# Folds turned by a transposing transfer instead of TensorE, with statistics, row sums and the LoRA scale moved to ScalarE

## Chip, core and metric

The kernel runs on one core of one Trainium2 chip. The metric is the device time of one execution in microseconds (us). TensorE (PE in the rows) multiplies matrices, VectorE (DVE), ScalarE (ACT) and GpSimd (POOL) work on tiles, and SyncE (SP) issues most of the transfers. Each engine runs its own instructions in order and waits on semaphores for the others.

## What is computed

The reference, cut to what matters (constants filled in):

```python
K = einsum('chn,hnl->chl', Wc, exp(dt_Lambda[..., None] * pos)).real        # (64, 128, 1024)
h = K
# attention by autocorrelation, per row of 1024
x = layernorm(h);  f = rfft(x);  corr = irfft(f * conj(f))
weights, delay = top_k(corr, 6);  p = softmax(weights)
h = h + sum_k p[k] * x[(l + delay[k]) % 1024]
# linear layer with eight LoRA experts, chosen by the mean over the 128 rows of one tile
y = layernorm(h)
coeffs = softmax((mean(y, axis=1) @ Wq.T) @ lora_keys.T / sqrt(128))
h = h + y @ W_org.T + einsum('be,bser,ero->bso', coeffs, y @ lora_down, lora_up)
```

## The kernel before

There are 64 tiles of 128 rows by 1024. A first part (up to about 275 us) computes K for all of them and writes it to `k_rows` in memory. Then `tower` runs one step for each tile, written as a software pipeline: step i works on tiles i+3 down to i-1 at once. A hardware loop holds two steps, and each engine has its instructions of a step in an order written out by hand. `upto(engine, name, r, u, off)` makes an engine wait until the event `name` has happened for tile i+off; `has(r, u, off)` is true when that tile exists.

**What happens to a tile.** SyncE loads its row block into `kt` (L736) and later, twice side by side, copies it to `k_twice` (L752), from which rolled rows can be gathered. VectorE takes mean and variance of `kt` (`stats`, L914 to L921), GpSimd makes the scale (L796, L798), ScalarE writes the normalized rows `xn` (L859). The rows are folded: VectorE makes `evn` and two quarters of `fo` (L1027 to L1034), GpSimd makes `odd` and the other two (L802, L814, L815). TensorE turns `fo` in eight 128x128 transposes into `tr` (L1117), ScalarE copies that to the f16 high part of `foT` (L838), VectorE makes the low part (L978). The forward product `fe` (24 matmuls, L1103) is squared by ScalarE (`sq`, L868), GpSimd adds the two halves (`pw`, L808), TensorE turns `pw` (4 transposes), and `pT` high and low (L876, L930) feed the backward product (12 matmuls, L1111). VectorE finds the correlation's greatest values and their places (`cb`, L1039 to L1067), GpSimd issues five gathers from `k_twice` into `gb` (L790), ScalarE starts the sum from a copy of the row block, `kb` (L851), and VectorE adds the five gathered tiles (L1009) to get `x2`.

**The second half.** VectorE takes the statistics of `x2`, ScalarE writes `x2n` (L886), TensorE turns it in eight transposes into `tr`, ScalarE copies `tr` to the high part of `xT` (L896), VectorE makes the low part (L1049) and sums `tr` over the rows (`xsum`, L942), from which come the scores `sc` (L946, L949) and a small product `mean` (L1141), whose softmax gives the experts' weights. TensorE multiplies `xT` with the down matrices (24 matmuls of 512 columns into `hps`, L1079), VectorE scales that to `hs` (L991), TensorE turns `hs` (4 transposes), ScalarE and VectorE make `hT`; the base product (48 matmuls, L1086) and the up product (24 matmuls, L1094) add into `acc`, and VectorE adds `acc` to `x2` (L938).

Every f32 operand of a product is split into a high and a low f16 part, and three of the four partial products are computed; so each chunk is three passes. `tr` is one PSUM buffer of two banks for all transposes. TensorE's order in a step is in the excerpt of the next section but one.

Of the kernel before, what the change touches and what calls it, by code (L numbers as in the profile page):

```python
# [8 lines left out]
F16 = mybir.dt.float16  # L9
# [6 lines left out]
P = 128  # L16
# [26 lines left out]
GATHERS = 5  # L43

# [545 lines left out]
def tower(nc, v):  # L590
# [8 lines left out]
    with ExitStack() as ctx:  # L599
# [3 lines left out]
        def sem(name):  # L603
            return ctx.enter_context(nc.semaphore(name))

        u16 = sb("u16", [P, 2, RC, L], F16)
        kt = sb("kt", [P, 2, L])
# [4 lines left out]
        fo = sb("fo", [P, 2, 4, Q])  # L612
# [6 lines left out]
        gb = sb("gb", [P, GATHERS, L])  # L619
        x2 = sb("x2", [P, 2, L])  # L620
# [8 lines left out]
        ex8 = sb("ex8", [P, E])  # L629
        soft = sb("soft", [P, 4])  # L630
        st = sb("st", [P, 12])
        mv = sb("mv", [P, 2])
# [8 lines left out]
        m8 = sb("m8", [P, 8])  # L641
        i8 = sb("i8", [P, 8], U32)
        lag = sb("lag", [P, GATHERS], U32)
        mir = sb("mir", [P, 3])
        own = sb("own", [P, 2])
        notown = sb("notown", [P, 2])
        keep = sb("keep", [P, 4])
        idx = sb("idx", [P, GATHERS], U32)
        rowbase = sb("rowbase", [P, 1], U32)
        val = sb("val", [P, 6])  # L650
        nv0 = sb("nv0", [P, 1])
        e6 = sb("e6", [P, 6])
        wsum = sb("wsum", [P, 1])
# [13 lines left out]
        down_loaded = sem("down_loaded")  # L667

# [4 lines left out]
        names = ("stats1 rstd1 norm1 xn_ready fold_even even_folded fold_odd1 fold_odd t1_done foT_hi foT_lo f_done sq_done "  # L673
                 "p_ready t2_done pT_hi pT_lo i_done o_copied corr_done vals_ready wexp_done "
                 "wf_ready acc0_done x2_ready stats2 rstd2 norm2 x2n_ready t3_done xT_hi xT_lo xsum_ready down_done sc_ready "
                 "mean_done smax_done sexp_done hs_ready h_tr hT_hi hT_lo base_done acc_done out_ready").split()
        S = {n: sem(n) for n in names}
        gathered = [sem(f"gathered{s}") for s in range(GATHERS)]
        down_st = gb[:, 0:RC, :].rearrange("p a b -> p (a b)").rearrange("p (c o) -> p c o", c=IC)
# [21 lines left out]
        def upto(eng, name, r, u, off, per=1):  # L701

            sm = S[name]
            if isinstance(r, int):
                if 2 * r + u + off >= 0:
                    eng.wait_ge(sm, per * (2 * r + u + off + 1))
            else:
                eng.wait_ge(sm, r * (2 * per) + per * (u + off + 1))
# [9 lines left out]

        @block.sync
        def _(sp):  # L720
# [3 lines left out]
            def step(r, u):  # L724
                t4, t3, t2, tm = ((u + o) % 2 for o in (4, 3, 2, -1))
                row4, row2, rowm = (number(r, 2 * H, (u + o) * H) for o in (4, 2, -1))
# [3 lines left out]
                gone_need = number(r, 2, u + 2)  # L730
                if has(r, u, 4):
# [8 lines left out]
                if has(r, u, 2):  # L740

                    if has(r, u, 1):
                        sp.wait_ge(S["acc0_done"], gone_need)
                    sp.dma_start(kb[:, :], k_rows[bass.ds(row2, H), :]).then_inc(base_loaded[t2], 16)
                if has(r, u, 3):

                    for copy in range(2):
# [4 lines left out]
                        sp.dma_start(copies[t3][copy], kt[:, t3]).then_inc(doubled[t3], 16)  # L752

# [3 lines left out]
            sp.dma_start(down_st, down.rearrange("(c p) o -> p c o", p=P)).then_inc(down_loaded, 16)  # L757
            step(-2, 1)
            sp.dma_start(half[:, :, :], w_chunks[:, WH:IC]).then_inc(half_loaded, 16)
            step(-1, 0)  # L760
            step(-1, 1)

            sp.wait_ge(w_lo, 1)
            sp.dma_start(half[:, :, :], up.rearrange("(c p) o -> p c o", p=P)).then_inc(half_loaded, 16)
# [6 lines left out]
        def _(pool):  # L771
# [4 lines left out]
            pool.wait_ge(const_ready, 3)  # L776

            def step(r, u):
                if has(r, u, 1):


                    if at(r, u, -1):
# [433 lines left out]
```

## Time and profile before

| | us |
|---|---|
| median of 3 runs | 2171.18 (2170.71 to 2171.68) |
| the profiled execution | 2169.25 |
| its span, first to last instruction | 2167.4 |
| TensorE busy | 1928.2 (89%) |
| VectorE busy | 1853.5 (86%) |
| GpSimd busy | 828.6 (38%) |
| ScalarE busy | 796.6 (37%) |

Busy times are sums of instruction lengths; an engine can also be held between instructions, and the matmuls' ends are modelled so that one row overlaps the next. Start times are firmer than lengths: the distance between two starts is what an instruction occupies of its queue. Over 32 of the 40 slices of the span TensorE is 90% busy or more; the first part of the kernel and the first steps of the pipeline lie before.

### The profile page before, as it was taken

What the parts mean: (1) busy time and instruction counts of PE and PEld (TensorE: products, weight loads), DVE (VectorE), ACT (ScalarE), POOL (GpSimd) and SP (SyncE); (2) the same over time, 40 slices, a digit from 0 to 9 for tenths busy, and PEclk for the clock granted to TensorE, in tenths of its full rate; (3) what the DMA queues carried; (4) which work ended last, traced back from release to release, by engine and by line L of the source; (5) the groups of instructions that cost most, each with busy time, mean ns of one, the idle gap of its engine ahead of it and who ended that gap; (6) DMA issues with size and microseconds to landing.
All of it is one profiled execution on the core that took longest, in us unless ns stands there. A gap on an engine that the chain in (4) does not pass through costs nothing.

```text
span 2167.4 us, 32865 instructions
## 1 busy us (share of the span) xinstructions
PE 1928.2 (89%) x10644; PEld 1115.5 (51%) x10644; DVE 1853.5 (86%) x3587; ACT 796.6 (37%) x1435; POOL 828.6 (38%) x913
## 2 busy tenths in 40 slices
PE   0467537999999999999999999999999999999998
PEld 0455423555555555555555555555555555555553
DVE  8999758888888888888888888888888888888874
ACT  6699832332333323333233332233323333233321
POOL 3000042444444444444444444444444444444431
PEclk9999858999999999999999999999999999999999
DMA  5277764555555545555555545555555555555542
GB/s 217 86 217 230 208 237 165 185 190 188 174 194 192 173 177 177 181 194 191 187 174 194 188 168 181 180 183 194 184 185 183 194 186 170 180 180 185 184 156 78
DMA packets 120071, 394.80 MB, mean 182 GB/s; under 512 B 12272, under 2 KB 12656, under 8 KB 119920
## 3 DMA queue, kind: packets, MB, share of 16 engines
q1 hardware_dynamic: 73968, 226.73, 29.3%
q0 software_dynamic: 46080, 167.79, 24.2%
q8 instruction: 11, 0.18, 0.0%
q14 instruction: 12, 0.10, 0.0%
HBM read 260.25 MB, written 134.22 MB: 182 GB/s over the span
## 4 chain that ended last, share of the span: by engine, by line
PE 31%; DVE 28%; DVEq 11%; issue 6%; POOL 5%; ACT 4%; DMA 2%; POOLq 0%; ACTq 0%
DVE x L1009 11%; PE acc L1086 11%; PE hps L1079 7%; PE acc L1094 4%; PE fe L1103 4%; PE tr L1117 3%; POOL pw L808 3%; DVEq L1011 2%; DVE st L914 2%; DVE x L938 2%; DVEq L916 2%; DMA gb<-k_twice,idx 2%; DVEq L1052 2%; DVE foT L978 2%; PE fe L1111 2%
## 5 line engine op out<-in xcount | busy, mean ns | idle before, releaser
L1086 PE MATMUL acc<-w,xT 128*128 128x512 f16 x3072 | 693.8, 379 | 0.0
L1009 DVE SCALAR_TENSOR_TENSOR x<-gb,wfac,x 128x1024 f32<-128x1024 f32 x320 | 521.3, 1629 | 27.8 <-DMA gb<-k_twice,idx 14.0
L1086 PEld LDWEIGHTS acc<-w,xT 128*128 128x128 f16 x3072 | 301.0, 99 | 320.0
L790 POOL DMA_INDIRECT gb<-k_twice,idx x320 | 307.8, 962 | 154.2 <-issue 154.2
L1094 PE MATMUL acc<-u,hT 128*128 128x512 f16 x1536 | 352.2, 379 | 1.9 <-DVE u L1022 1.0
L1079 PE MATMUL hps<-d,xT 128*128 128x512 f16 x1536 | 344.7, 381 | 9.9 <-DVE xT L1049 9.9
L1079 PEld LDWEIGHTS hps<-d,xT 128*128 128x128 f16 x1536 | 145.7, 98 | 204.0 <-DVE xT L1049 33.5
L1094 PEld LDWEIGHTS acc<-u,hT 128*128 128x128 f16 x1536 | 149.9, 98 | 156.6 <-DVE hT L926 1.4
L886 ACT ACTIVATE x2n<-x,n 128x1024 f32<-128x1024 f32 x64 | 79.4, 1240 | 382.2 <-POOL n L820 382.2
L582 PE MATMUL ps_k<-wav,wp 128*128 128x256 f32 x512 | 130.6, 419 | 77.9 <-DVE wp L566 77.9
L1103 PE MATMUL fe<-fwd,foT 128*128 128x256 f16 x1536 | 181.5, 276 | 10.4 <-DVE foT L978 9.7
L787 POOL TENSOR_TENSOR idx<-lag,rowbase 128x5 uint32<-128x5 uint32 x64 | 12.3, 193 | 448.3 <-DVEq L1067 448.3
L1103 PEld LDWEIGHTS fe<-fwd,foT 128*128 128x128 f16 x1536 | 149.3, 99 | 50.6 <-issue 14.6
L838 ACT ACTIVATE foT<-tr 128x1024 f16<-128x1024 f32 x64 | 65.5, 1023 | 271.2 <-PE tr L1117 271.2
L582 PEld LDWEIGHTS ps_k<-wav,wp 128*128 128x128 f32 x512 | 107.2, 212 | 101.0 <-ACT kst L522 54.0
L808 POOL TENSOR_TENSOR pw<-sq 128x512 f32<-128x512 f32 x64 | 113.3, 1771 | 78.9 <-ACT sq L868 78.9
L802 POOL TENSOR_TENSOR odd<-xn 128x511 f32<-128x511 f32 x64 | 98.9, 1545 | 99.4 <-ACT xn L859 99.4
L818 POOL TENSOR_TENSOR n<-c,mhalf 128x1 f32<-128x1 f32 x64 | 35.2, 550 | 250.3 <-DVEq L921 250.3
L531 ACT ACTIVATE pr<-wb,s2b 128x64 f32<-128x64 f32 x512 | 123.8, 335 | 14.8 <-DVE s2b L548 14.8
L814 POOL TENSOR_TENSOR fo<-odd 128x256 f32<-128x256 f32 x64 | 107.3, 1677 | 0.1
L938 DVE SCALAR_TENSOR_TENSOR x<-acc,scale,x 128x1024 f32<-128x1024 f32 x64 | 82.1, 1284 | 27.9 <-issue 16.2
L1111 PE MATMUL fe<-inv,pT 128*128 128x258 f16 x768 | 97.8, 277 | 8.5 <-DVE pT L930 8.5
(186 smaller groups left out, 2609.0 us busy)
## 6 DMA issues: line engine op xcount, KB each, us to landing
k_twice<-kt SPq DMA_DIRECT2D x128, 512.0 KB, 3.5
k_rows<-kst SPq DMA_DIRECT2D x64, 512.0 KB, 6.4
kt<-k_rows SPq DMA_DIRECT2D x64, 512.0 KB, 3.2
kb<-k_rows SPq DMA_DIRECT2D x64, 512.0 KB, 6.4
out<-x SPq DMA_DIRECT2D x64, 512.0 KB, 3.3
gb<-k_twice,idx POOLq DMA_INDIRECT x320, 7.2
wa<-in_w_re SPq DMA_DIRECT2D x16, 256.0 KB, 2.8
wb<-in_w_im SPq DMA_DIRECT2D x16, 256.0 KB, 3.0
```

Of the source, the lines that this page charges most:

```text
L531: last = nc.scalar.activation(pr[:, u, j, k], wb[:, u, j], ACT.Copy, scale=s2b[:, u, j, k:k + 1])
L582: last = nc.tensor.matmul(ps[:, j, q * PART:(q + 1) * PART], wp[:, u, j, 2 * q:2 * q + 2].rearrange("p a c -> p (a c)"), wav[:, u, j], sta ...
L790: G.indirect_dma_start(gb[:, s], None, twice[(u + 1) % 2], bass.IndirectOffsetOnAxis(ap=idx[:, s:s + 1], axis=0)).then_inc(gathered[s], 16)
L808: G.tensor_tensor(pw[:, :], sq[:, 0], sq[:, 1], ALU.add).then_inc(S["p_ready"], 1)
L814: G.tensor_tensor(fo[:, a, 2], lo, hi, ALU.subtract).then_inc(S["fold_odd"], 1)
L938: stt(x2[:, t], acc[:, :, :].rearrange("p a b -> p (a b)"), scale[:, 3:4], x2[:, t], ALU.mult, ALU.add).then_inc(S["out_ready"], 1)
L1009: last = stt(x2[:, t], gb[:, s], wf[:, t, s:s + 1], x2[:, t], ALU.mult, ALU.add)
L1079: m = mm(hps[:, :], x[:, a, c], d16[:, b, c], start=first, stop=last)
L1086: m = mm(acc[:, o], x[:, a, c], w16[:, b, c, o * 512:(o + 1) * 512], start=c == 0 and (a, b) == (0, 0), stop=False, skip_group_check=True)
L1094: m = mm(acc[:, o], hT[:, a, c], u16[:, b, c, o * 512:(o + 1) * 512], start=False, stop=c == RC - 1 and a == 1, skip_group_check=True)
L1103: m = mm(fe[:, part // 2, (part % 2) * Q:(part % 2 + 1) * Q], foT[:, a, 2 * part + c], fwd[:, b, 2 * part + c], start=c == 0 and (a, b) == ...
L1111: m = mm(fe[:, part, 0:MS], pT[:, a, 2 * part + c], inv[:, b, 2 * part + c], start=c == 0 and (a, b) == (0, 0), stop=c == 1 and a == 1)
```

## The change

**The turning of `fo`.** ScalarE now makes the f16 high part `fh[:, 0]` from `fo` itself and VectorE the low part `fh[:, 1]`, both ahead of the turn. SyncE then issues one transposing transfer from `fh` to `foT` (512 KB), a step ahead of the forward product that uses it. The eight transposes of `fo`, and the two PSUM reads behind them, are gone; `fo` is now a single buffer.

**TensorE's order.** The forward product stands right behind the down product, `mean` stands ahead of the down product and not behind it, the base product is cut into chunks 0-1, 2-3 and 4-7, and `pw` is turned ahead of `hs`.

**Moves to ScalarE.** The statistics of `kt` are two passes with accumulated sums and two small instructions (`rows`). `xT` high is written in eight pieces of 128 columns, each of which also accumulates its column of `xsum`. `hs` is made in eight pieces of 64 columns, scaled by `coef`.

**Moves to and on VectorE.** `pw` is added there and not on GpSimd. The sums of the gathered tiles go into `part_sum`; four of them stand ahead of `pw`, the fifth behind `pT`. Scores are made right behind `xT`'s low part, which is made in two halves. The places of the greatest values are worked out with predicated copies, so that GpSimd needs no addition before it issues the gathers, which it now does at the end of a step and not at the start of the next one. SyncE loads `kb` a step earlier.

**Start.** The rest of the base weights (`half`) is loaded ahead of the second `kt`; the up matrices get their own buffer and are split in step -2, not in step 0.

The core of the diff:

```diff
@@ SyncE
+                if has(r, u, 3):
+                    sp.wait_ge(S["fold_lo"], fold_need)
+                    sp.dma_start(foT[:, :, :, :].rearrange("p a c h -> p (a c) h"),
+                                 fh[:, :, :].rearrange("p a f -> p (a f)"), transpose=True).then_inc(S["fold_turned"], 16)
@@ ScalarE
+            def rows(r, u, off):
+                a = (u + off) % 2
+                dma_upto(act, k_loaded, r, u, off)
+                A(swept[:, :], kt[:, a], ACT.Copy, accum_out=rows1[:, 0:1]).then_inc(S["row_sum"], 1)
+                upto(act, "row_sum", r, u, off)
+                A(c1[:, a, 1:2], rows1[:, 0:1], ACT.Copy, scale=-1.0 / L).then_inc(S["mean1"], 1)
+                upto(act, "mean1", r, u, off)
+                A(swept[:, :], kt[:, a], ACT.Square, bias=c1[:, a, 1:2], accum_out=rows1[:, 1:2])\
+                    .then_inc(S["row_squares"], 1)
...
+                    upto(act, "fold_turned", r, u, 2, 16)
+                    upto(act, "fold_odd", r, u, 3, 2)
+                    upto(act, "even_folded", r, u, 3)
+                    A(fh[:, 0], fo[:, :, :].rearrange("p a b -> p (a b)"), ACT.Copy).then_inc(S["fold_hi"], 1)
...
+                    for e in range(E):
+                        last = A(hs[:, e * R:(e + 1) * R], hps[:, e * R:(e + 1) * R], ACT.Copy, scale=coef[:, e:e + 1])
+                    last.then_inc(S["hs_ready"], 1)
...
-                    A(xT[:, t, 0].rearrange("p c h -> p (c h)"), tr[:, :, :].rearrange("p a b -> p (a b)"), ACT.Copy)\
-                        .then_inc(S["xT_hi"], 1)
+                    for b in range(2):
+                        for c in range(4 * b, 4 * b + 4):
+                            last = A(xT[:, t, 0, c], tr[:, b, (c % 4) * P:(c % 4 + 1) * P], ACT.Copy,
+                                     accum_out=xsum[:, c:c + 1])
+                        last.then_inc(S["xT_hi"], 1)
@@ VectorE
-                    V.tensor_reduce(xsum[:, :], tr[:, :, :].rearrange("p a (c h) -> p (a c) h", h=P), axis=AX, op=ALU.add)\
-                        .then_inc(S["xsum_ready"], 1)
+                    upto(dve, "t2_done", r, u, 1)
+                    upto(dve, "sq_done", r, u, 2)
+                    V.tensor_tensor(pw[:, :], sq[:, 0], sq[:, 1], ALU.add).then_inc(S["p_ready"], 1)
@@ TensorE
+                    upto(pe, "sc_ready", r, u, 0)
+                    mm(mean[:, :], mean_of[:, :], sc[:, :], start=True, stop=True).then_inc(S["mean_done"], 1)
+                    upto(pe, "xT_lo", r, u, 0, 2)
                     down_product(x).then_inc(S["down_done"], 1)
-                    transposes(tr_flat, fo[:, a].rearrange("p a b -> p (a b)"), 8).then_inc(S["t1_done"], 1)
```

TensorE's queue in a step of the loop, before (`fo`, `hs`, `pw` and `x2n` are turned into `tr`; `mean` is the product of the scores):

```order
L1079 MATMUL hps<-d,xT 128x512 x24
L708 REGISTER_ALU x2
L1117 MATMUL tr<-ident,fo 128x128 x8
L1141 MATMUL mean<-sc,mean_of 128x8
L1086 MATMUL acc<-w,xT 128x512 x18
L1103 MATMUL fe<-fwd,foT 128x256 x24
L1086 MATMUL acc<-w,xT 128x512 x12
L1117 MATMUL tr<-ident,hs 128x128 x4
L1117 MATMUL tr<-ident,pw 128x128 x4
```

And now, from the transposes of `x2n` on to the same place:

```order
L1146 MATMUL tr<-ident,x2n 128x128 x8
L1123 MATMUL acc<-u,hT 128x512 x12
L1159 MATMUL mean<-sc,mean_of 128x8
L712 REGISTER_ALU
L1108 MATMUL hps<-d,xT 128x512 x24
L712 REGISTER_ALU
L1132 MATMUL fe<-fwd,foT 128x256 x24
L1115 MATMUL acc<-w,xT 128x512 x12
L712 REGISTER_ALU
L1146 MATMUL tr<-ident,pw 128x128 x4
L1146 MATMUL tr<-ident,hs 128x128 x4
```

The transposes of `fo` are gone, `mean` has moved from behind the down product to its front, and 12 base matmuls stand between the forward product and the transposes of `pw`.

VectorE's queue at the turn of a step, now (`xT` is the low part, `sc` the scores, `soft` belongs to the softmax of `mean`):

```order
L1072 COPY wfac<-nk 128x1
L712 REGISTER_ALU
L1089 TENSOR_TENSOR xT<-tr,xT 128x512
L712 REGISTER_ALU
L1089 TENSOR_TENSOR xT<-tr,xT 128x512
L1092 TENSOR_TENSOR xkq<-kq,xsum 128x64
L1096 TENSOR_REDUCE sc<-xkq 128x8
```

Before, the low part was one instruction of 1024 columns, and the scores followed only in the next step, behind the addition to `x2` and the sum over `tr`.

ScalarE's queue in the first half of a step, now:

```order
L930 ACTIVATE xT,xsum<-tr 128x128 x8
L712 REGISTER_ALU
L939 ACTIVATE part_sum<-kb,wfac 128x1024
L861 ACTIVATE xn<-kt,n 128x1024
L865 ACTIVATE ex,soft<-mean,soft 128x8
L712 REGISTER_ALU x2
L872 ACTIVATE fh<-fo 128x1024
L879 ACTIVATE hs<-hps,coef 128x64 x8
L885 ACTIVATE sq<-fe 128x1024
```

Before, the squares `sq` stood directly behind `xn`; now the high part of the folds and the eight pieces of `hs` stand between them.

## Rows read from the trace of the kernel before

**Rows 1.** Windows view: stretch, length, busy us (count) per engine, clock, DMA share, GB/s.

```profile
1000.00:1500.00 500.00, 487.82 (x2771) 273.08 (x2769) 436.88 (x939) 154.53 (x229) 220.68 (x247) 1.00 0.53 183
```

**Rows 2.** Timeline, TensorE, down products of tiles 1 and 63: start, us, instruction.

```profile
374.24 5.35 PE L1079 MATMUL hps<-d,xT 128*128 128x512 f16 x24 [2.45 <-DVE xT L1049]
...
2141.49 5.35 PE L1079 MATMUL hps<-d,xT 128*128 128x512 f16 x24
```

**Rows 3.** Timeline, TensorE, one tile from its down product to the next.

```profile
1545.27 5.35 PE L1079 MATMUL hps<-d,xT 128*128 128x512 f16 x24
1550.46 1.04 PE L1117 MATMUL tr<-ident,fo 128*128 128x128 f32 x8
1551.33 0.29 PE L1141 MATMUL mean<-sc,mean_of 128*128 128x8 f32 x2
1551.47 4.04 PE L1086 MATMUL acc<-w,xT 128*128 128x512 f16 x18
1555.54 2.79 PE L1103 MATMUL fe<-fwd,foT 128*128 128x256 f16 x24
1558.17 2.75 PE L1086 MATMUL acc<-w,xT 128*128 128x512 f16 x12
1560.76 0.60 PE L1117 MATMUL tr<-ident,hs 128*128 128x128 f32 x4
...
1566.84 2.75 PE L1094 MATMUL acc<-u,hT 128*128 128x512 f16 x12
1570.41 1.09 PE L1117 MATMUL tr<-ident,x2n 128*128 128x128 f32 x8 [0.81 <-ACT x2n L886]
1571.34 2.75 PE L1094 MATMUL acc<-u,hT 128*128 128x512 f16 x12
1574.25 2.12 PE L1079 MATMUL hps<-d,xT 128*128 128x512 f16 x9 [0.16 <-DVE xT L1049]
```

**Rows 4.** Timeline, last tile: from the transposes of `x2n` towards the down product.

```profile
2138.89 2.75 PE L1094 MATMUL acc<-u,hT 128*128 128x512 f16 x12
2139.15 1.02 ACT L896 ACTIVATE xT<-tr 128x1024 f16<-128x1024 f32 x1 [1.24 <-PE tr L1117]
2140.20 1.23 DVE L1049 TENSOR_TENSOR xT<-tr,xT 128x1024 f16<-128x1024 f32 x1 [4.53 <-ACT xT L896]
```

**Rows 5.** Timeline, VectorE, the scores of one tile.

```profile
1007.45 0.27 DVE L946 TENSOR_TENSOR xkq<-kq,xsum 128x64 f32<-128x64 f32 x1
...
1007.79 0.22 DVE L949 TENSOR_REDUCE sc<-xkq 128x8 f32<-128x64 f32 x1
```

**Rows 6.** Lines by form, ScalarE: shapes, count, busy us, mean ns, idle before.

```profile
L531 ACT ACTIVATE pr<-wb,s2b 128x64 f32<-128x64 f32 x512 | 123.8, 335 | 14.8 <-DVE s2b L548 14.8
...
L859 ACT ACTIVATE xn<-kt,n 128x1024 f32<-128x1024 f32 x64 | 79.1, 1236 | 24.8 <-POOL n L798 24.7
...
L896 ACT ACTIVATE xT<-tr 128x1024 f16<-128x1024 f32 x64 | 65.5, 1023 | 77.9 <-PE tr L1117 77.9
...
L890 ACT ACTIVATE osb<-fe 128x257 f32<-128x257 f32 x64 | 23.4, 365 | 0.0
...
L843 ACT ACTIVATION_READ_ACCUMULATOR ex<-mean,soft 128x1 f32 x64 | 12.4, 193 | 0.0
```

**Rows 7.** The page's groups: VectorE's sums, GpSimd's two folds and its addition.

```profile
L1009 DVE SCALAR_TENSOR_TENSOR x<-gb,wfac,x 128x1024 f32<-128x1024 f32 x320 | 521.3, 1629 | 27.8 <-DMA gb<-k_twice,idx 14.0
...
L808 POOL TENSOR_TENSOR pw<-sq 128x512 f32<-128x512 f32 x64 | 113.3, 1771 | 78.9 <-ACT sq L868 78.9
L802 POOL TENSOR_TENSOR odd<-xn 128x511 f32<-128x511 f32 x64 | 98.9, 1545 | 99.4 <-ACT xn L859 99.4
...
L814 POOL TENSOR_TENSOR fo<-odd 128x256 f32<-128x256 f32 x64 | 107.3, 1677 | 0.1
```

**Rows 8.** The page's DMA issues: KB each, median us to landing.

```profile
k_twice<-kt SPq DMA_DIRECT2D x128, 512.0 KB, 3.5
...
gb<-k_twice,idx POOLq DMA_INDIRECT x320, 7.2
...
half<-in_w_org SPq DMA_DIRECT2D x2, 2048.0 KB, 15.4
```

**Rows 9.** Timeline, VectorE, first steps: tile 1's statistics, up matrices' low part.

```profile
287.05 0.69 DVE L914 BATCH_NORM_STATS2 st<-kt 128x6 f32<-128x512 f32 x1 [0.94 <-DMA kt<-k_rows]
...
364.10 4.87 DVE L1022 SCALAR_TENSOR_TENSOR u<-half,scale,u 128x1024 f16<-128x1024 f32 x4
```

More of the change, by code:

```diff
@@ L43 @@
 GATHERS = 5
+MIRRORED = 3
 GROW, SIGN, PHASE, SHIFT = range(4)
@@ L606, in tower @@
         u16 = sb("u16", [P, 2, RC, L], F16)
+        up_st = sb("up_st", [P, RC, L])
         kt = sb("kt", [P, 2, L])
@@ L619, in tower @@
         gb = sb("gb", [P, GATHERS, L])
+        part_sum = sb("part_sum", [P, L])
         x2 = sb("x2", [P, 2, L])
@@ L699, in has, with upto @@
             return not isinstance(r, int) or 0 <= 2 * r + u + off < NT
-        def upto(eng, name, r, u, off, per=1):
+        def upto(eng, name, r, u, off, per=1, short=0):
             sm = S[name]
@@ L820, in step @@
                     G.tensor_tensor(n2[:, 1:2], c2[:, 1:2], n2[:, 0:1], ALU.mult).then_inc(S["norm2"], 1)
+                if has(r, u, 4):
+                    scale1(r, u, 4)
+                if has(r, u, 2):
+                    if at(r, u, -2):
+                        pool.wait_ge(down_lo, 1)
+                    dma_upto(pool, doubled, r, u, 2, 32)
+                    upto(pool, "x2_ready", r, u, 1)
+                    upto(pool, "vals_ready", r, u, 2)
+                    pool.sem_inc(may_gather, 1)
+                    for s in range(GATHERS):
+                        G.indirect_dma_start(gb[:, s], None, twice[u % 2],
+                                             bass.IndirectOffsetOnAxis(ap=lag[:, s:s + 1], axis=0)).then_inc(gathered[s], 16)
             steps(pool, step)
@@ L1012, in step @@
-                    last.then_inc(S["x2_ready"], 1)
-                if not has(r, u, 1):
-                    low_parts(r, u)
+                    for s in range(0, 4):
+                        gather_sum(r, u, s)
+                if has(r, u, 2):
+                    upto(dve, "t2_done", r, u, 1)
+                    upto(dve, "sq_done", r, u, 2)
+                    V.tensor_tensor(pw[:, :], sq[:, 0], sq[:, 1], ALU.add).then_inc(S["p_ready"], 1)
+                    V.tensor_copy(nk[:, :], n1[:, u % 2]).then_inc(S["kept1"], 1)
@@ L1015, in step @@
+                if has(r, u, 1):
+                    gather_sum(r, u, 4)
+                if has(r, u, 0):
+                    upto(dve, "hT_hi", r, u, 0)
+                    V.tensor_tensor(hT[:, 1].rearrange("p c h -> p (c h)"), tr[:, 1],
+                                    hT[:, 0].rearrange("p c h -> p (c h)"), ALU.subtract).then_inc(S["hT_lo"], 1)
                 if has(r, u, 1):
@@ new lines, in step @@
+                    for b in range(2):
+                        upto(dve, "xT_hi", r, u, 1, 2, 1 - b)
+                        V.tensor_tensor(xT[:, t, 1, 4 * b:4 * b + 4].rearrange("p c h -> p (c h)"), tr[:, b],
+                                        xT[:, t, 0, 4 * b:4 * b + 4].rearrange("p c h -> p (c h)"), ALU.subtract)\
+                            .then_inc(S["xT_lo"], 1)
+                    V.tensor_tensor(xkq[:, :, :], kq[:, :, :].rearrange("p c e -> p e c"),
+                                    xsum[:, :].unsqueeze(1).broadcast_to([P, E, IC]), ALU.mult)
@@ L1068, in _ @@
+                    dve.drain()
+                    upto(dve, "mean_done", r, u, 0)
+                    V.tensor_reduce(sc[:, :], xkq[:, :, :], axis=AX, op=ALU.add).then_inc(S["sc_ready"], 1)
             steps(dve, step)
```

405 lines of the change are left out of this document (184 added, 221 removed).

## The prediction, made before the changed kernel was run

> **What bounds the kernel now.** I read four views. First the windows view of the steady stretch [rows 1]: in 500 us TensorE's rows add up to 487.8, VectorE's to 436.9, ScalarE's only to 154.5 and GpSimd's to 220.7, and the granted clock is 1.00, the upper level of 2.4 GHz. So two engines are near full and two have room. Busy sums overlap, though, so I then read starts in the timeline. The down products of tiles 1 and 63 start at 374.24 and 2141.49 [rows 2]: 62 periods of 28.50 us. Inside one period [rows 3], 28.98 us long, the reader is to look for distances larger than the work. A block of 12 base or up matmuls takes 2.60 (1558.17 to 1560.76; the block ahead of the last down product takes the same, [rows 2, 4]). By that measure there is 0.97 of idle before the transposes of `x2n`, 0.31 before the down product, and 0.18 in front of the forward product (18 matmuls should take 3.89 and the next block starts after 4.07). What is left is work: 28.98 - 0.97 - 0.31 - 0.18 = **27.5 us a tile**. TensorE is the bound, with about 1 us of waiting per tile on top, and those waits are for products of VectorE's full queue.
>
> Third, the way from the transposes of `x2n` to the down product that needs them [rows 4], since a pipeline that is TensorE-bound can only lose where TensorE has too little of other work. When the transposes are done the up product starts (2138.89); ScalarE starts on `tr` 0.26 later, takes 1.02, VectorE starts 0.03 later, takes 1.23, and the down product starts 0.06 after that, at 2141.49 [rows 2]. The way is 2.60 long, and the 12 up matmuls beside it last 2.60: here the cover is just enough, with nothing to spare.
>
> **The change, part by part.** *Transposes of `fo` gone.* They hold TensorE from 1550.46 to 1551.33 [rows 3]: 0.87 us a tile. All else TensorE does is only put in another order, so its work becomes 27.52 - 0.87 = 26.65 us.
>
> *The sum over rows on ScalarE, and `mean` ahead of the down product.* This lengthens exactly the way that had nothing to spare. ScalarE now writes `xT` in eight pieces, each with a read of its accumulator. No row shows such a piece. A copy from PSUM of 1024 columns takes 1023 ns and one of 257 takes 365 [rows 6], 0.86 ns a column, so 128 columns take 0.255. Short instructions overlap: the 512 of L531 last 335 ns each but have 123.8 us together, 242 a piece, so 93 ns overlap. The read of an accumulator is 193 ns. If both overlap so, a piece is 0.255 - 0.093 + 0.193 - 0.093 = 0.26 us; if the read is hidden wholly it is 0.16; if neither overlaps, 0.45. I take 0.26, since the overlap is seen for short instructions in a row, and the ends stay for the range. Eight are 2.1, plus the last one's end 0.1: 2.2 in place of 1.02. VectorE does the first half beside them; the second half starts 0.03 behind and costs half of 1.23, 0.62. Then the scores: 0.34 from the start of `xkq` to the start of the reduction, which takes 0.22 [rows 5]. Then 0.06 to TensorE and 0.14 of `mean` (1551.33 to 1551.47). The way is 0.26 + 2.2 + 0.03 + 0.62 + 0.34 + 0.22 + 0.06 + 0.14 = 3.87, against 2.60 of up product and the 0.14 of `mean` itself: **1.13 us of idle a tile** in front of the down product (0.33 with pieces of 0.16, 2.65 with 0.45). TensorE's clock should not fall for it: before the product at 374.24 it was idle 2.45 us [rows 2] and the 24 matmuls still took 5.35, as in the steady stretch [rows 3].
>
> *The squares' way to `pw`.* Behind the forward product stand 12 base matmuls, 2.60 us, then the transposes of `pw`. Counting from the start of the down product: forward ends at 5.19 + 2.63 = 7.8, so `pw` is due at 10.4. ScalarE ended `xT` some 1.3 before that start, then `part_sum` and `xn`, 1.24 each [rows 6], end near 1.1. GpSimd's folds then take 1.55, 1.68 and 1.2 to 1.7 (L815 is not among the rows; I use L814's 1.68 for its top) [rows 7] and end at 5.5 to 6.0. Behind them on ScalarE: `fh` high, 1.05, the eight pieces of `hs`, at 0.20 to 0.24 each (64 columns, the pitch of L531 and less for PSUM) 1.7 to 2.0, and the squares, 1.02. VectorE's `pw` follows, 0.69 for 512 columns as half of L1049 and a little, so it is ready at 10.1 to 10.9. VectorE itself is free for it if its four sums, started near 3.3, end by then: they cost 1.63 on average in the trace [rows 7], with GpSimd's `pw` (1.77 a tile) beside them, which is now gone; 6.5 gives 9.8. So the wait in front of the transposes of `pw` is 0 to 0.5; I take 0.2.
>
> *What is hidden.* VectorE loses the first statistics, the sum over `tr` and `hs` and gains `pw`; it then has a few us a tile free, all in front of `xT`'s low part, so the wait for `x2n` (0.97 in [rows 3]) goes. ScalarE's two passes for the statistics (about 3.4 us in front of `x2n`) end near 19.5 of a period of 28 and `x2n` near 20.8, while its transposes are due at 23.0: cover 2 us. The gathers are issued from about 21 on; at 7.2 us each to landing [rows 8] the first lands about 1 us into the next step and is used at 3.3. If that cover goes, each us late is a us a tile. On SyncE the doubling and `kb` now stand behind the new transfer; they are needed half a period later.
>
> *The transposing transfer.* No row shows one. It is issued when the low part of `fh` is made, near 11.8, and needed by ScalarE (before it writes the next `fh`) and by TensorE near 5.2 of the next step: 21 us of cover. Plain transfers of the same 512 KB land in 3.5 us, the indirect ones in 7.2, one of four times the size in 15.4 [rows 8]. All are under 21, so I take it as hidden, at zero. By the Trainium skill ("VectorE: DVE Perf Modes", section "The three transpose paths") a 128x128 block costs 390 ns on TensorE and 1309 ns by transfer, and its advice is to use TensorE where PSUM will do; sixteen blocks one after another would by that figure be an estimated 20.9 us, just inside the cover. In this trace eight f32 transposes took 0.87 us in a row. By the page the sum would not change, but with almost no cover left.
>
> **Sum for a tile:** 26.65 + 1.13 + 0.2 = **27.98 us** against 28.50: 0.52 less, over 62 periods -32 us.
>
> **The first steps cost time.** SyncE loads 2 MB of base weights ahead of the second `kt`. Before, tile 1's statistics waited for that load to 287.05 [rows 9]; 2 MB more at the queue's pace, between 8 and 15.4 us [rows 8], moves it, and behind it on ScalarE stands the down weights' high part. The up matrices' low part (4.87, [rows 9]) moves from step 0 ahead of the first sums, which costs nothing in all. The fold goes through two more passes and a transfer with nothing beside it, about 5 us more, and three times ScalarE's 3.4 us of statistics stand in front of something that is waited for. I count 8 + 5 + 4 = 17 us, with 5 and 28 as bounds.
>
> Together -32 + 17 = -15: 2169.25 - 15 = **2154 us** for an execution such as the profiled one; the median of the runs was 2 us above that one, so 2154 to 2156. I say 2155.
>
> **Rivals.** (1) *The way through ScalarE is shorter than I count*, because accumulator reads hide under the next piece. Piece 0.16: idle 0.33, period 27.2, 62 x 1.3 = -81, +17: 2105. For it: the overlap of L531. Against: a read has a length of its own in every row. (2) *It is longer, and the kernel gets slower.* If a piece costs its full 0.45, idle is 2.65 and the period 29.5: +62 + 17 = 2248; half of that, with 0.36, gives a period of 28.8 and 2204. It decides from a piece of 0.29, where the gain per tile no longer pays the start. For it: the trace shows no row of pieces with reads in between. (3) *The transposing transfer is late* or holds the queues: each us above 21 us to landing is a us a tile, 62 us in all, in front of the forward product; landing in 22 us gives 2217, slower too. For it: nothing in this trace is faster by being transposed; against: the margin of a factor 3 to the nearest row. The Trainium skill's figure cited above ("VectorE: DVE Perf Modes", "The three transpose paths") puts an estimated landing at 20.9 us, on the edge of this case. (4) *The start costs the bound of 28 or the squares' way the bound of 0.5*, and the gain is eaten: 2166 to 2185. (5) *The engine that frees does not matter:* TensorE gets its 0.87 back but some other chain keeps the period at 28.5; then only the start counts, 2175 to 2186.
>
> **Chances.** My sum 0.48, rival 1 0.18, rival 2 0.14, rival 3 0.08, rival 4 0.08, rival 5 0.04. A measurement of this kernel tells about 0.2% (4.3 us) from no change. The sum's own spread (2140 to 2170) is faster in nearly all; faster 0.48 x 0.93 + 0.18 = 0.62, within 0.2% 0.10 (the rest of the sum's spread, half of rival 4, a part of 5), slower 0.28. The range leaves out half of rival 1's far end and rivals 2 and 3 beyond the first step: 2100 to 2206.
>
> **What would show it.** After: no transposes of `fo`, work of 26.6 to 26.7 a tile. Right: a wait of about 1.1 us in front of `mean` or the down product, ended by VectorE's `sc`, in every tile; the wait for `x2n` gone; `pw` late by 0 to 0.5; pieces of `xT` every 0.26 us; transposing transfer landed well under 21 us with no engine waiting on it; tile 1's down product near 390 in place of 374. Wrong: a TensorE wait for `foT` or for `tr` elsewhere, a period not equal to 26.65 plus the waits named, a granted clock under 1.00 in the steady stretch, or sums waiting for gathers.

## The result, and the profile after

| us | before | after |
|---|---|---|
| median | 2171.43 (2170.71 to 2172.81, 4 runs) | 2183.74 (2181.88 to 2184.42, 4 runs) |
| span of the profiled execution | 2167.4 | 2180.1 |
| down product of tile 1 starts | 374.24 | 390.93 |
| down product of tile 63 starts | 2141.49 | 2154.26 |
| one period (62 between them) | 28.50 | 28.44 |

The change makes the kernel slower: ratio after to before 1.0055, interval 1.0037 to 1.0072. The prediction was 2155 and "faster". The table splits the miss already (62 periods lie between the two down products). The start costs 390.93 - 374.24 = 16.7 us, which was foreseen (17). The 62 periods give back 62 x 0.06 = 4 us and not 32. Together +12.7, which is the difference of the spans.

The page's line of the queue that carries most (packets, MB, share); then the windows view of the stretch of [rows 1]:

```profile
q1 hardware_dynamic: 207088, 260.29, 36.6%
```

```profile
1000.00:1500.00 500.00, 473.69 (x2631) 259.13 (x2629) 388.25 (x884) 248.52 (x726) 161.46 (x211) 1.00 0.61 200
```

TensorE lost 14 us of its 488 in 500 us, VectorE 49, the granted clock is 1.00 as before. Every engine that was near full has become less full, and the period is the same: the work went, and waiting came. The waits view of the same stretch (engine, operation, what it waited for: us in total, times, longest) says where TensorE stands now:

```profile
PE mean L1159 <- DVE sc L1096: 16.5, 17, 1.0
...
PE tr L1146 <- DVE pw L1014: 9.8, 18, 0.6
```

Two places, both in every tile, both for a product of VectorE. The timeline of TensorE over one tile puts them in order (it answers to [rows 3]):

```profile
1018.75 5.34 PE L1108 MATMUL hps<-d,xT 128*128 128x512 f16 x24
...
1026.55 2.75 PE L1115 MATMUL acc<-w,xT 128*128 128x512 f16 x12
...
1029.77 0.66 PE L1146 MATMUL tr<-ident,pw 128*128 128x128 f32 x4 [0.47 <-DVE pw L1014]
...
1043.25 2.75 PE L1123 MATMUL acc<-u,hT 128*128 128x512 f16 x12
...
1046.93 0.39 PE L1159 MATMUL mean<-sc,mean_of 128*128 128x8 f32 x2 [0.92 <-DVE sc L1096]
1047.17 3.18 PE L1108 MATMUL hps<-d,xT 128*128 128x512 f16 x14
```

By starts: from 1026.55 to 1029.77 are 3.22 us for a block of 2.60, a wait of 0.62 (0.77 in the tile before). From the up product at 1043.25 to the down product at 1047.17 are 3.92, of which 2.60 and `mean` 0.14 are work, a wait of 1.18 (1.24 in the tile before). The other gaps hold no wait. So 28.42 is 26.62 of work and 1.80 of waiting. The wait for `x2n` of [rows 3] is gone.

**The way to `mean`**, for the tile before (it answers to [rows 4, 5]):

```profile
1014.77 2.75 PE L1123 MATMUL acc<-u,hT 128*128 128x512 f16 x12
...
1016.03 0.29 ACT L930 ACTIVATE xT<-tr 128x128 f16<-128x128 f32 x1
1016.19 0.23 ACT L930 ACTIVATION_READ_ACCUMULATOR xT<-tr 128x1 f32 x1
...
1016.28 0.30 ACT L930 ACTIVATE xT<-tr 128x128 f16<-128x128 f32 x1
...
1018.17 0.22 DVE L1096 TENSOR_REDUCE sc<-xkq 128x8 f32<-128x64 f32 x1
```

A piece of `xT` comes every 0.25 us (1016.03 to 1016.28), its accumulator's read inside. From 1014.77 to the down product at 1018.75 the way is 3.98; 3.87 was forecast.

**The way to `pw`**, in the same tile:

```profile
1019.53 1.26 POOL L807 TENSOR_TENSOR odd<-xn 128x511 f32<-128x511 f32 x1 [1.40 <-ACT xn L861]
...
1019.84 1.50 DVE L994 TENSOR_TENSOR evn<-xn 128x511 f32<-128x511 f32 x1
...
1022.07 0.82 DVE L999 TENSOR_TENSOR fo<-evn 128x256 f32<-128x256 f32 x1
...
1023.52 5.36 DVE L972 SCALAR_TENSOR_TENSOR part_sum<-gb,wfac,part_sum 128x1024 f32<-128x1024 f32 x4
...
1026.81 1.02 ACT L885 ACTIVATE sq<-fe 128x1024 f32<-128x1024 f32 x1 [0.79 <-PE fe L1132]
...
1029.02 0.69 DVE L1014 TENSOR_TENSOR pw<-sq 128x512 f32<-128x512 f32 x1
```

The squares started only when the forward product was done (the 0.79 of waiting in ScalarE's row) and are there at 1027.83, 9.1 us behind the down product. TensorE could have taken `pw` at 1029.15. But VectorE is inside its four sums until 1028.88: they began 4.8 us behind the down product and not 3.3. Ahead of them stand VectorE's folds, which now run beside GpSimd's. The view of lines by form, mean ns of one, before and after:

```profile
L1027 DVE TENSOR_TENSOR evn<-xn 128x511 f32<-128x511 f32 x64 | 44.3, 693 | 13.7 <-issue 11.0 <-ACT xn L859 2.3
...
L1028 DVE COPY evn<-xn 128x2 f32<-128x2 f32 x64 | 11.5, 179 | 0.0
```

```profile
L994 DVE TENSOR_TENSOR evn<-xn 128x511 f32<-128x511 f32 x64 | 85.4, 1334 | 20.6 <-ACT xn L861 20.6
...
L995 DVE COPY evn<-xn 128x2 f32<-128x2 f32 x64 | 44.6, 697 | 0.0
```

The same addition of 511 columns goes from 693 to 1334 ns, the copy of two columns from 179 to 697. In the timeline the addition ends 0.55 us behind GpSimd's `odd` (1021.34 and 1020.79). The trace of before has the like, at another place: four sums of gathered tiles beside GpSimd's folds and its `pw`. Each takes 1.84 there; the fifth, with GpSimd idle, takes 1.28.

```profile
1556.29 7.36 DVE L1009 SCALAR_TENSOR_TENSOR x<-gb,wfac,x 128x1024 f32<-128x1024 f32 x4
```

**Start.** ScalarE's first pass over tile 1 waits for the load of `kt`, until 290.34 ([rows 9] had tile 1 at 287.05), and behind its splitting of the weights comes the softmax on which the gathers' weights hang:

```profile
290.34 1.06 ACT L841 ACTIVATE swept<-kt 128x1024 f16<-128x1024 f32 x1 [3.28 <-DMA kt<-k_rows]
```

```profile
325.45 0.22 DVE L1064 SCALAR_TENSOR_TENSOR wsum<-e,wsum 128x1 f32<-128x1 f32 x1 [7.79 <-ACT e L921]
```

From there VectorE works nearly without a gap until it has made the second tile's `pw`, for which TensorE waits 28.20 us. The splitting of the base (4.48) and up (5.49) matrices, the folds and the four sums all stand in front of it:

```profile
331.14 5.49 DVE L1084 SCALAR_TENSOR_TENSOR u<-up_st,scale,u 128x4096 f16<-128x4096 f32 x1
...
345.52 1.09 PE L1146 MATMUL tr<-ident,pw 128*128 128x128 f32 x4 [28.20 <-DVE pw L1014]
```

Before, GpSimd made that `pw`, and its transposes started at 322.90. The forward product of the same tile started at 314.75 before and starts at 314.53 now, so the pipeline is not late up to there.

### The profile page after: what moved, and what is told of

Same layout as the page of the kernel before. It is cut to its first block, busy times and chain, and to the rows that moved or that the text cites. A ratio compares the mean times of both kernels' runs of the same rounds, so it can differ in the third digit from the quotient of the medians.

```text
span 2180.1 us, 33425 instructions
## 1 busy us (share of the span) xinstructions
PE 1877.9 (86%) x10132; PEld 1064.8 (49%) x10132; DVE 1678.8 (77%) x3392; ACT 1149.3 (53%) x3291; POOL 622.1 (29%) x787
## 3 DMA queue, kind: packets, MB, share of 16 engines
q1 hardware_dynamic: 207088, 260.29, 36.6%
## 4 chain that ended last, share of the span: by engine, by line
PE 33%; DVE 28%; issue 13%; ACT 7%; DVEq 6%; DMA 1%; ACTq 0%; SPq 0%
PE acc L1115 23%; DVE part_sum L972 14%; ACT xT L930 6%; PE fe L1140 4%; DVE evn L994 4%; PE tr L1146 3%; DVE fo L999 2%; DVE xT L1089 2%; DVEq L996 2%; DVE pw L1014 2%; DVE x L984 2%; DVEq L990 2%; PE acc L1123 1%; PE hps L1108 1%; DVEq L1004 1%
## 5 line engine op out<-in xcount | busy, mean ns | idle before, releaser
L831 POOL DMA_INDIRECT gb<-k_twice,lag x320 | 307.0, 959 | 187.0 <-DVEq L1059 107.9
L972 DVE SCALAR_TENSOR_TENSOR part_sum<-gb,wfac,part_sum 128x1024 f32<-128x1024 f32 x256 | 328.6, 1283 | 14.4
L1089 DVE TENSOR_TENSOR xT<-tr,xT 128x512 f16<-128x512 f32 x128 | 88.5, 692 | 235.7 <-ACT xT L930 235.7
L930 ACT ACTIVATE xT<-tr 128x128 f16<-128x128 f32 x512 | 133.6, 293 | 212.1 <-issue 201.5
L872 ACT ACTIVATE fh<-fo 128x1024 f16<-128x1024 f32 x64 | 67.7, 1057 | 197.5 <-DVE fo L1000 197.5
L899 ACT ACTIVATE osb<-fe 128x257 f32<-128x257 f32 x64 | 24.8, 387 | 209.6 <-PE fe L1140 209.6
L890 ACT ACTIVATE pT<-tr 128x512 f16<-128x512 f32 x64 | 38.2, 597 | 177.3 <-PE tr L1146 177.3
L879 ACT ACTIVATE hs<-hps,coef 128x64 f32<-128x64 f32 x512 | 111.0, 326 | 13.6 <-PE hps L1108 13.5
L930 ACT ACTIVATION_READ_ACCUMULATOR xT<-tr 128x1 f32 x512 | 114.7, 224 | 0.0
L807 POOL TENSOR_TENSOR odd<-xn 128x511 f32<-128x511 f32 x64 | 86.2, 1346 | 88.9 <-ACT xn L861 88.9
```

What stands on the lines that cost most here:

```text
L831: G.indirect_dma_start(gb[:, s], None, twice[u % 2], bass.IndirectOffsetOnAxis(ap=lag[:, s:s + 1], axis=0)).then_inc(gathered[s], 16)
L879: last = A(hs[:, e * R:(e + 1) * R], hps[:, e * R:(e + 1) * R], ACT.Copy, scale=coef[:, e:e + 1])
L930: last = A(xT[:, t, 0, c], tr[:, b, (c % 4) * P:(c % 4 + 1) * P], ACT.Copy, accum_out=xsum[:, c:c + 1])
L972: stt(part_sum[:, :], gb[:, s], weight, part_sum[:, :], ALU.mult, ALU.add)
L1089: V.tensor_tensor(xT[:, t, 1, 4 * b:4 * b + 4].rearrange("p c h -> p (c h)"), tr[:, b], xT[:, t, 0, 4 * b:4 * b + 4].rearrange("p c h -> p ...
```

## Experiments

Ratios are to the kernel before, timed together with each run; the period is the mean from tile 1's down product to tile 63's.

Theory at this point: the period is TensorE's 26.6 us of work plus two waits in series, 1.2 in front of `mean` and 0.6 to 0.8 in front of `pw`, each removable by order alone; the transposing transfer costs nothing; the start is a third account. Rivals: the two waits hide one another, so that removing one brings up the other or a third chain keeps 28.4; or the transfer disturbs everything.

**More cover for the way to `mean`.** `x2n` is turned one chunk earlier, so that 18 up matmuls stand behind its transposes and not 12.

```diff
-            TURN_AT, BACK_AT, ROW_AT = 2, 4, 2
+            TURN_AT, BACK_AT, ROW_AT = 2, 4, 1
```

> The changed kernel with one number altered: six of the up matmuls move from in front of the transposes of x2n to behind them, so that 18 and not 12 stand beside the way from x2n to the mean product. Theory (that way, 3.9 to 4.0 us long against 2.6 us of cover, is idle time of TensorE in every tile): with 3.9 us of cover the wait of 1.2 us goes, the period falls from 28.5 to 27.3 us and the time by 62 x 1.2 = 75 us, to about 2109. Rival (another chain holds the period, such as x2n being late, which is then due 1.3 us earlier): the wait turns up in front of the transposes of x2n instead, and the time stays within 15 us of 2183.

Measured: 2104.98 against 2170.78 of before, ratio 0.9701 (0.9685 to 0.9717). TensorE's timeline:

```profile
1014.59 4.05 PE L1123 MATMUL acc<-u,hT 128*128 128x512 f16 x18
1018.48 0.28 PE L1159 MATMUL mean<-sc,mean_of 128*128 128x8 f32 x2
```

`mean` stands 3.89 us behind the start of the up product, the work of 18 matmuls, and waits for nothing. The period is (2077.09 - 391.2) / 62 = 27.19, which is 1.25 less: the whole wait. Six matmuls in another place are worth 79 us.

**`pw` ahead of the fourth sum.**

```diff
-                    for s in range(0, 4):
+                    for s in range(0, 3):
                         gather_sum(r, u, s)
                 ...
                     V.tensor_tensor(pw[:, :], sq[:, 0], sq[:, 1], ALU.add).then_inc(S["p_ready"], 1)
+                if has(r, u, 1):
+                    gather_sum(r, u, 3)
```

> The changed kernel with VectorE's addition for pw moved ahead of the fourth sum of gathered tiles. Theory (pw is late because four sums stand in front of it; the squares are there 1.2 us before it starts): pw is ready 0.5 us before it is due, the wait of 0.6 to 0.8 us in front of its transposes goes, the period falls to 27.9, the time by about 43 us to 2141. Rival (the squares themselves, behind the pieces of hs on ScalarE, are what is late): the wait stays at 0.5 or more and the time falls by under 10 us.

Measured: 2137.7, ratio 0.9851 (0.9834 to 0.9869), period 27.70. VectorE and TensorE:

```profile
1011.13 2.75 PE L1117 MATMUL acc<-w,xT 128*128 128x512 f16 x12
...
1012.52 0.69 DVE L1014 TENSOR_TENSOR pw<-sq 128x512 f32<-128x512 f32 x1 [0.41 <-ACT sq L885]
...
1013.72 0.60 PE L1148 MATMUL tr<-ident,pw 128*128 128x128 f32 x4
```

Now VectorE waits 0.41 for the squares, and the transposes follow the base block after 2.59, without a wait. The 0.74 us are those that stood there. ScalarE's side of the way to `pw` was never late; the fourth sum was.

**Both.**

> Both edits together, the six up matmuls behind the transposes and pw ahead of the fourth sum. Theory (the two waits are all that TensorE waits for): the period falls to TensorE's work, 26.65 us, and the time by 62 x 1.9 = 117 us to about 2066. Rival (the waits hide a third chain, for instance VectorE, which now starts its step only when the longer up block is done): a new wait of 0.3 us or more a tile, time 2085 or more.

Measured: 2081.46, ratio 0.9594 (0.9577 to 0.9611), period 26.84: between the 2066 of the theory and the 2085 of the rival. The single gains add up to 1.25 + 0.74 = 1.99, and 1.60 came. All the waiting there was is 28.44 - 26.62 = 1.82, so 0.17 of the 1.99 was never there to be won; the other 0.22 is a new wait. GpSimd issues its gathers up to 1.8 us behind the down product, and only then starts `odd` (1.8 behind it and not 0.8). VectorE's fold, which started first, ends behind that, and the sums start 5.9 us behind the down product and not 4.8. `pw` is late again by a little:

```profile
1008.30 5.34 PE L1110 MATMUL hps<-d,xT 128*128 128x512 f16 x24
...
1009.91 2.03 DVE L994 TENSOR_TENSOR evn<-xn 128x511 f32<-128x511 f32 x1
1010.11 1.27 POOL L807 TENSOR_TENSOR odd<-xn 128x511 f32<-128x511 f32 x1
...
1014.18 4.00 DVE L972 SCALAR_TENSOR_TENSOR part_sum<-gb,wfac,part_sum 128x1024 f32<-128x1024 f32 x3
...
1019.09 0.66 PE L1148 MATMUL tr<-ident,pw 128*128 128x128 f32 x4 [0.24 <-DVE pw L1014]
```

**The start.** The second `kt` is loaded ahead of the base weights, and ScalarE's exponentials go ahead of splitting them.

```diff
@@ SyncE, ahead of the base weights
+            sp.dma_start(kt[:, 1], k_rows[H:2 * H, :]).then_inc(k_loaded[1], 16)
@@ ScalarE: this block moves from ahead of the exponentials to behind them
                 if at(r, u, -2):
                     act.wait_ge(half_loaded, 32)
                     A(w16[:, 0, WH:IC], half[:, :, :], ACT.Copy, scale=scale[:, 0:1]).then_inc(w_hi, 1)
```

> The changed kernel with two edits in its first steps only: the second kt is loaded ahead of the 2 MB of base weights, and ScalarE takes the exponentials of tile 0 ahead of splitting the base and up matrices, which stood in front of them. Theory (the start costs the changed kernel 16 to 18 us, a part of it by these two orders: 3.4 us of waiting for kt and about 3 us of waiting for the exponentials): the down product of tile 1 starts 6 us earlier, near 385, with the same period after it, 2177 in all. Rival (other work fills both waits, the start is bound by the splitting itself): under 2 us.

Measured: 2174.9 against 2172.36, ratio 1.0012 (1.0002 to 1.0022). Tile 1's down product starts at 384.40, 6.5 us earlier, the period stays at 28.44. The softmax no longer waits 7.79 but

```profile
315.54 0.22 DVE L1065 SCALAR_TENSOR_TENSOR wsum<-e,wsum 128x1 f32<-128x1 f32 x1 [0.59 <-ACT e L916]
```

and is done 9.9 us earlier. Both edits were made at once, so their shares are not known. About 10 us of the start's 16.7 remain, and no run took them apart. The rows of the start above point at VectorE's queue ahead of the second tile's `pw`, with the 5.49 us of the up matrices in it.

**A plain transfer in place of the transposing one.** Same bytes, same place and waits; what stands in `foT` is then not turned, so the correlation is computed from the wrong rows.

```diff
-                    sp.dma_start(foT[:, :, :, :].rearrange("p a c h -> p (a c) h"),
-                                 fh[:, :, :].rearrange("p a f -> p (a f)"), transpose=True).then_inc(S["fold_turned"], 16)
+                    sp.dma_start(foT[:, :, :, :].rearrange("p a c h -> p (a c h)"),
+                                 fh[:, :, :].rearrange("p a f -> p (a f)")).then_inc(S["fold_turned"], 16)
```

> The changed kernel with the transposing transfer replaced by a plain one of the same 512 KB from fh to foT: the folds are not turned, so the correlation is computed from the wrong rows. Theory (the transposing transfer is hidden and costs nothing): within 4 us of the changed kernel's 2184. Rival (its many small packets, 2080 a tile, hold up the gathers and loads that VectorE and ScalarE wait for): faster by 20 us or more.

Measured: 2182.83, ratio 1.0049 (1.003 to 1.0067), period 28.44. Turning the data on its way costs nothing that can be measured here. A kernel with only 16 bytes a partition in place of the transfer gave no result, so what the transfer costs against none at all is not shown.

**The row sums left out.** `xT` in two passes of 512 columns, `xsum` a constant, so the experts' weights are not those of the tile.

```diff
-                        for c in range(4 * b, 4 * b + 4):
-                            last = A(xT[:, t, 0, c], tr[:, b, (c % 4) * P:(c % 4 + 1) * P], ACT.Copy,
-                                     accum_out=xsum[:, c:c + 1])
-                        last.then_inc(S["xT_hi"], 1)
+                        A(xT[:, t, 0, 4 * b:4 * b + 4].rearrange("p c h -> p (c h)"), tr[:, b], ACT.Copy)\
+                            .then_inc(S["xT_hi"], 1)
```

> The changed kernel without the sum over the rows: ScalarE writes the high part of xT in two passes of 512 columns, xsum is a constant, so the experts' weights are not computed from the tile. Theory (the eight pieces with their accumulator reads, 2.18 us, are what makes the way from x2n to the mean product longer than its cover): two passes take 1.1, the way falls from 3.95 to about 2.85, the wait from 1.2 to 0.1, the period to 27.4 and the time by 62 x 1.1 = 68 us to about 2116. Rival (the scores, which now stand in the way too, or another chain are enough to hold the period): a wait of 0.6 or more stays, time over 2145.

Measured: 2114.54, ratio 0.9733 (0.9714 to 0.9751), period 27.36. The way:

```profile
1019.70 2.75 PE L1122 MATMUL acc<-u,hT 128*128 128x512 f16 x12
...
1019.95 1.08 ACT L930 ACTIVATE xT<-tr 128x512 f16<-128x512 f32 x2 [3.26 <-issue]
...
1022.63 1.24 PE L1107 MATMUL hps<-d,xT 128*128 128x512 f16 x5
```

It is 2.93 long and not 3.98. So it is the pieces that lengthen the way by a good 1 us, at the 0.25 us a piece read above, near the 0.26 worked out from [rows 6]. The piece-wise sums themselves are no loss once the cover is longer: the kernel with 18 matmuls keeps them and is faster than this one.

**The fastest version.** More cover; `pw` behind two sums, the other two behind it, then the low parts of `pT` and `fh`; and the start's two edits.

```diff
-            TURN_AT, BACK_AT, ROW_AT = 2, 4, 2
+            TURN_AT, BACK_AT, ROW_AT = 2, 4, 1
-                    for s in range(0, 4):
+                    for s in range(0, 2):
                         gather_sum(r, u, s)
                 ...
                     V.tensor_tensor(pw[:, :], sq[:, 0], sq[:, 1], ALU.add).then_inc(S["p_ready"], 1)
+                if has(r, u, 1):
+                    for s in range(2, 4):
+                        gather_sum(r, u, s)
                 ... and the start's edits, and fh's low part moved behind pT's
```

> All edits that helped or should: six up matmuls moved behind the transposes, pw behind two of the sums (the third and fourth, then pT's and fh's low parts follow), and the two edits of the start. Theory: the remaining wait for pw, 0.2 to 0.4 us a tile in the run with pw behind three sums, goes: 62 x 0.28 = 17 us, and the start gives 6: about 2058. Rival (pT's low part, now behind more of VectorE's queue, becomes late for the backward product, or x2n for its transposes): 2075 or more.

Measured: 2072.57 against 2172.36, ratio 0.9541 (0.9523 to 0.9559). Against the kernel with both edits it gains 9 us, and tile 1's down product starts 9.6 earlier (379.89 for 389.46); the period, 26.85, gained nothing. So the expectation of 2058 missed: the 17 us that it gave to the place at `pw` did not come, and the start gave 9.6 and not 6. VectorE is free in time now, and the squares are the late one. Timeline, from the down product on:

```profile
999.43 5.34 PE L1112 MATMUL hps<-d,xT 128*128 128x512 f16 x24
...
1001.82 2.21 DVE L1000 TENSOR_TENSOR fo<-evn 128x256 f32<-128x256 f32 x1
1002.45 1.29 POOL L808 TENSOR_TENSOR odd<-xn 128x511 f32<-128x511 f32 x1
...
1005.52 1.06 ACT L873 ACTIVATE fh<-fo 128x1024 f16<-128x1024 f32 x1 [4.15 <-POOL fo L815]
...
1009.17 0.69 DVE L1015 TENSOR_TENSOR pw<-sq 128x512 f32<-128x512 f32 x1 [1.10 <-ACT sq L886]
```

GpSimd's folds, behind its issues of the gathers, begin 3.0 us behind the down product and not 0.8. The folds, `fh` and `hs` pass the delay to the squares, and `pw` is ready 10.4 us behind the down product, just when it is due. TensorE's rows there:

```profile
1007.23 2.75 PE L1119 MATMUL acc<-w,xT 128*128 128x512 f16 x12
1009.91 0.66 PE L1150 MATMUL tr<-ident,pw 128*128 128x128 f32 x4
...
1022.11 4.05 PE L1127 MATMUL acc<-u,hT 128*128 128x512 f16 x18
...
1026.29 4.04 PE L1112 MATMUL hps<-d,xT 128*128 128x512 f16 x18
```

The block ahead of `pw` takes 2.68, a wait of 0.08; from the up product to the down product are 4.18 for 3.89 + 0.14 of work, a wait of 0.15. With 26.62 of work that is the period of 26.85: in the steady part order has next to nothing left to give, and the next gain has to come from TensorE's work or from the start.

**The first sum ahead of the folds**, on the changed kernel and on the fastest one, so that VectorE's folds and GpSimd's lie less beside one another.

```diff
+                if has(r, u, 1):
+                    upto(dve, "acc0_done", r, u, 1)
+                    gather_sum(r, u, 0)
                 ... the folds
-                    for s in range(0, 4):
+                    for s in range(1, 4):
```

> The changed kernel with the first of the four sums of gathered tiles moved ahead of VectorE's part of the folds. Theory (VectorE's folds cost 3.3 us and not 1.65 because GpSimd's folds start on the same event and run beside them, so the sums start 1.5 us later than I counted): run 1.3 us later, most of VectorE's folds no longer lie beside GpSimd's, the four sums and the folds together end 0.6 to 1.2 us earlier, the wait in front of the transposes of pw falls from 0.7 to 0.2 or less, and the time by about 30 us to 2153. Rival (the overlap costs whichever instruction of VectorE lies beside GpSimd's, so the sum becomes as much longer as the folds become shorter): the wait stays above 0.5 and the time within 8 us of 2183.

Measured: 2175.51 against 2169.46, ratio 1.0027 (1.0014 to 1.0039), period 28.32 for 28.44. The hoped-for 30 us did not come. The rival's account fits, though the time is 8.2 us below 2183.74, at the edge of its 8.

```profile
1018.01 1.26 POOL L807 TENSOR_TENSOR odd<-xn 128x511 f32<-128x511 f32 x1 [1.40 <-ACT xn L861]
...
1018.33 2.02 DVE L972 SCALAR_TENSOR_TENSOR part_sum<-gb,wfac,part_sum 128x1024 f32<-128x1024 f32 x1
...
1020.50 0.98 DVE L997 TENSOR_TENSOR evn<-xn 128x511 f32<-128x511 f32 x1
```

The fold is shorter, 0.98 for 1.50, and the sum that took its place takes 2.02, where the mean in the changed kernel was 1.28. Most of what VectorE loses beside GpSimd moves to whatever it does there.

> The fastest version so far (2072.6) with its first sum moved ahead of the folds. Theory: pw there waits for the squares and not for VectorE, so nothing is won at pw; the folds' later high part pushes hs and the squares back: 0 to 10 us slower than 2072.6. Rival (VectorE's shorter folds pull the whole step forward): faster by 5 us or more.

Measured: 2128.67, ratio 0.9815 (0.9798 to 0.9831), 56 us slower than the fastest version, where 0 to 10 was expected. The direction was right and the size was not: the squares, already late in that version, got later, and the period is 27.75.

```profile
1023.26 1.71 POOL L832 DMA_INDIRECT gb<-k_twice,lag  x1 [0.30 <-issue]
...
1024.99 1.27 POOL L808 TENSOR_TENSOR odd<-xn 128x511 f32<-128x511 f32 x1
...
1031.97 0.69 DVE L1017 TENSOR_TENSOR pw<-sq 128x512 f32<-128x512 f32 x1 [2.46 <-ACT sq L886]
```

The last issue of a gather is 1.71 long beside VectorE's work, for 1.01 in the fastest version, and GpSimd's folds begin 3.7 us behind the down product (at 1021.27). Whether the issue was stretched by the sum beside it or by the fold behind it stays open.

## Why the prediction was wrong, by its own steps

- **TensorE's work, 26.65 a tile: right.** 26.62 measured, in the tile read above.
- **The way through ScalarE, 1.13 of idle: right.** 1.18 to 1.24, pieces of 0.25 where 0.26 was taken. Two runs show it: with more cover 1.25 of the period goes, without the pieces 1.08. Rivals 1 and 2 fall.
- **`x2n`, the transposing transfer and the clock: right.** No wait for `x2n`, a granted clock of 1.00 in the steady stretch. The transfer lands in a median 4.3 us:

```profile
foT<-fh SPq DMA_TRANSPOSE x64, 4.3
```

  and a plain one changes nothing, so rival 3 falls. TensorE waits for it once, for the very first tile. The estimated 20.9 us for sixteen blocks one after another, worked out from the 1309 ns that the Trainium skill ("VectorE: DVE Perf Modes", section "The three transpose paths") states for one 128x128 block of bf16, is not what this trace shows: here it is 4.3 us for all sixteen.
- **The squares' way to `pw`, "0 to 0.5; I take 0.2": the step that failed.** 0.62 and 0.77. The working took the size of this wait from ScalarE and held VectorE to be free in time. It was the other way round.
  - ScalarE was early. GpSimd's folds were counted to end 5.5 to 6.0 us behind the down product and end at 3.9, since they take 1.26, 1.05 and 0.72 and not 1.55, 1.68 and 1.2 to 1.7. The last piece of `hs` ends at 7.3, where the working's terms give 8.3 to 9.1. The squares then wait for the forward product and end at 9.1, where the terms give 9.3 to 10.1.
  - VectorE was late. Its four sums were taken to start at 3.3, and they start at 4.8, because its folds take 1.50 + 0.69 + 0.82 + 0.41 = 3.4 us. By the means of the trace before (0.69, 0.18, 0.43, 0.43) they take 1.7, and 1.65 is what had been counted (the expectation for the first sum ahead of the folds says so). The change put them beside GpSimd's, by starting both from the same `xn`, and a row of the fold alone was no bound for that.
  - A part of that was hidden by luck: the sums cost 5.36 and not 6.5. So they end 10.1 us behind the down product where the working had 9.8, and `pw` is ready at 11.0 when 10.4 was due.

  The run with `pw` ahead of the fourth sum shows that this one place is worth 0.74 us a tile. With folds of 1.7 us the sums would have ended ahead of the squares and `pw` in time; that is an estimate from these rows, as no run kept the two engines apart.
- **The sum.** 26.62 + 1.2 + 0.7 is 28.5, near the measured mean of 28.44; the prediction had 27.98. Of the missing 0.46 the wait for `pw` is 0.5, the way to `mean` up to 0.1, and the work -0.03; the two tiles read lie a little above the mean. Over 62 periods that is the 28 us by which the time missed.
- **The start, 17 us: right in its total (16.7), not in its parts.** The late `kt` was counted at 8 and is 3.3 (290.34 for 287.05). The wait of 7.79 for the softmax was not in the sum. The run that moved both shows 6.5 us for the two together. The low part of the up matrices was put at nothing, and its 5.49 us stand in front of the `pw` for which TensorE waits. The longer way of the fold, put at 5, does not show in the second forward product, which starts no later than before. That 8 + 5 + 4 came near 16.7 was luck.
- **The range held, the sign did not.** 2183.74 lies in the ranges of rival 4 (2166 to 2185) and rival 5 (2175 to 2186), and neither had the reason. Rival 4's start of 28 us did not come, and its 0.5 at `pw` alone gives about 2174; the wait went beyond that bound. Rival 5, with a chance of 0.04, is nearest in its numbers, a period of 28.5 and the start alone deciding. But it wanted another chain to hold the period, and two edits at TensorE's own waits shortened it by 1.25 and 0.74.

Where did the expected gain go? It turned into a new wait, at a place with no cover to spare, and the start then decided the sign. In the steady part it was a matter of order: with six matmuls and one sum moved, the same change gives a kernel 4.1% faster than before, and 4.6% with one more sum moved and the start's edits.

## What to carry to other kernels

Where one engine has nearly no idle time, write down for each product that it waits for how much of its own work stands between cause and use, and lengthen that first: six matmuls moved behind the transposes brought 1.25 us a tile, while the 0.87 us of TensorE's work a tile and the 175 us of VectorE's busy time that the change took off had brought 0.06. When an edit makes VectorE and GpSimd start from the same event, price both sides with rows in which they lie side by side, since the row of one alone is no upper bound; here the trace of before had such rows, at the sums. And add waits in series only with a discount: of 1.99 us that two edits gave singly, 1.60 came together. Singly they add up to more than all the waiting there was (1.82), and a shorter step brought the next engine's queue (here GpSimd's gathers) up against the same place.

## What the runs showed of the hardware that was not expected

- VectorE beside GpSimd: 511 columns of f32 added in 1334 ns for 693, 256 columns in 820 for 428 (a mean of 2064 in the fastest version), a copy of two columns in 697 for 179. Putting another operation there moves the loss and does not remove it (2.02 us for a sum of 1.28).
- The loss is not a factor. In 115 tiles of four runs (the changed kernel, more cover, `pw` ahead, both) VectorE's addition of 511 columns ends 0.53 to 0.57 us behind the end of GpSimd's `odd`. That holds whether it starts 0.25 us ahead of `odd`, and then takes 2.0 us, or 0.88 behind, and then takes 0.94. It looks as if VectorE's operation stood until GpSimd's was done. GpSimd can be the one that stands: with the sum of 2.02 us beside it, its fold of 256 columns took 1.59, for 1.05 in the changed kernel. This is read from the traces; no run was made to test it.
- A transposing transfer of 512 KB of f16 lands in 4.3 us and costs the run the same as a plain one, which lands in 2.9 (2183.74 and 2182.83). What does differ is the queue: its issue holds SyncE 1.9 us in the median and the plain one's 0.47, and it brings the packets in queue q1 to 207088, where the plain one has 83184 (73968 before the change).
- ScalarE reads an accumulator nearly in the shadow of the next pass: pieces of 128 columns with a read in between follow one another every 0.25 us, though the two together last 0.29 + 0.23.
